# Other PSUM banks for the last group's products, and the first half chunk's products on VectorE

## What was changed

It gives seven kinds of PSUM jobs of the last feed-forward group five banks that the scan has used (two tiles of decays and the B bank), once the scan has ended. The residual plus beta of the last but one group is added by GpSimd into SBUF rather than by TensorE into PSUM. All four products of the first half chunk are VectorE's, which reads du from PSUM, so that du isn't copied to SBUF there. The decays of the second unit are issued ahead of the loop. VectorE takes over the first norm of the last four tiles from ScalarE; GpSimd computes their roots earlier. The offsets of the jobs are new.

```diff
-BEFORE = dict(TRANSPOSE=-24, PROJ_XA=-23, PROJ_XB=-22, SILU=-19, PROJ_DBL=-18, PROJ_DT=-16, SOFT=-14, POOL_SOFT=-12,
+BEFORE = dict(TRANSPOSE=-27, PROJ_XA=-23, PROJ_XB=-21, SILU=-19, PROJ_DBL=-18, PROJ_DT=-17, SOFT=-14, POOL_SOFT=-13,
               PROJ_Z=-13, PROJ_B=-7)
...
-LAST = dict(GATE0=-5, GATE1=0, OUT=2, STAT1=3, ROOT1=3, NORM1=5, X1T=7, MIX0=4, MIX=10, TABLE=8, HB=10, HA=13,
-            HA_ACT=14, SCORES=13, CHOOSE=13, CHOICE=14, KEEP=16, DVE_KEEP=15, SECOND=19, STAT2=20, ROOT2=32,
-            NORM2=21, ROOT3=33, NORM3=37, OUT3=31)
-NORM0 = 4
-LATE = 5
+LAST = dict(X1B=5, GATE0=-6, GATE1=0, OUT=4, STAT1=3, ROOT1=2, NORM1=4, X1T=6, MIX0=4, MIX=6, TABLE=10, HB=11, HA=13,
+            HA_ACT=13, SCORES=13, CHOOSE=11, CHOICE=17, KEEP=20, DVE_KEEP=21, SECOND=26, STAT2=23, ROOT2=33,
+            NORM2=26, ROOT3=37, NORM3=44, OUT3=24)
+LATE = 4
...
+LASTBANK = dict(HB=2, HA=3, scores=4, choice=5, MA=2, MB=4, Y=6)
...
 def on_dve(s):
-    return s % NG in DVE_N
+    return s < NG or s % NG in DVE_N
...
         banks = [ps(f"bank{i}", [P, 512]) for i in range(2)]
+        banks += [dec[i // 2][:, i % 2 * 512:i % 2 * 512 + 512] for i in range(4)] + [b_bank]
...
                 if i > 0:
                     pe.wait_ge(bank_free[b], i)
+                elif b >= 2:
+                    pe.wait_ge(scan_done, UNITS)
                 return banks[b]
...
                 pe.wait_ge(*freed("dbl", c))
                 if c == 0:
-                    pe.wait_ge(rep_copied, 2)
-                    pe.wait_ge(dve_prod, len(DVE_N))
+                    pe.wait_ge(dve_prod, NG)
...
                     mm(cols[i], ident[:, :], x1[:, t, :], start=i == 0, stop=False)
-                    if c < NC - 1:
+                    if c < NC - 2:
                         mm(cols[2 + i], ident[:, :], x1[:, t, :], start=False, stop=False)
                         mm(cols[2 + i], ones[0:1, :], beta[0:1, :], start=False, stop=False)
...
-            copy_first(dt_rep, dec[1], 0)
-            copy_first(du_rep, by_bank, 1)
+            copy_first()
+            decays(1, range(J))
             for q in range(2 * STEPS):
                 s, odd = q // 2, q % 2
-                if s + 1 < UNITS:
+                if 0 < s < UNITS - 1:
                     decays(s + 1, range(J // 2 * odd, J // 2 * (odd + 1)))
...
-                if q == NORM0:
-                    norm0(2)
...
-                if q == past(NC - 1, "NORM1"):
-                    a, b = FFN_TILES[NC - 1]
-                    pool.wait_ge(*freed("out", NC - 1))
-                    tt(x1b[:, :, :], x1[:, a:b, :], beta[:, :].unsqueeze(1).broadcast_to([P, b - a, DM]), ALU.add
-                       ).then_inc(x1b_ready, 1)
+                for c in (NC - 2, NC - 1):
+                    if q == past(c, "X1B"):
+                        a, b = FFN_TILES[c]
+                        pool.wait_ge(*freed("out", c))
+                        tt(x1b[:, a - TILES + 4:b - TILES + 4, :], x1[:, a:b, :],
+                           beta[:, :].unsqueeze(1).broadcast_to([P, b - a, DM]), ALU.add).then_inc(x1b_ready, 1)
...
+            norm0_statistics(2)
             copy_first_dbl()
             softplus_first(0)
             softplus_first(1)
-            norm0_statistics(2)
+            norm0(2)
             product_with_b(0)
             scan(0)
```

More of the change, by code:

```diff
@@ L48 @@
 TAIL = dict(wo=BLK * DM, w1=PATHS * PW + PW, w2=3 * DM, gamma=DM, beta=DM, pathsel=3 * P)
-BEFORE = dict(TRANSPOSE=-24, PROJ_XA=-23, PROJ_XB=-22, SILU=-19, PROJ_DBL=-18, PROJ_DT=-16, SOFT=-14, POOL_SOFT=-12,
+BEFORE = dict(TRANSPOSE=-27, PROJ_XA=-23, PROJ_XB=-21, SILU=-19, PROJ_DBL=-18, PROJ_DT=-17, SOFT=-14, POOL_SOFT=-13,
               PROJ_Z=-13, PROJ_B=-7)
-PAST = dict(GATE0=-4, GATE1=1, OUT=2, STAT1=3, ROOT1=5, NORM1=5, X1T=6, MIX=7, HB=13, HA=14, HA_ACT=14, SCORES=14,
-            CHOOSE=15, CHOICE=15, KEEP=18, DVE_KEEP=18, SECOND=21, STAT2=23, ROOT2=23, NORM2=24, ROOT3=25, NORM3=30,
-            OUT3=32)
@@ L59 @@
-NEAR = dict(GATE0=-5, GATE1=2, OUT=2, STAT1=4, ROOT1=2, NORM1=6, X1T=6, MIX=9, HB=11, HA=14, HA_ACT=14, SCORES=12,
-            CHOOSE=13, CHOICE=14, KEEP=18, DVE_KEEP=19, SECOND=22, STAT2=22, ROOT2=24, NORM2=29, ROOT3=30, NORM3=32,
-            OUT3=38)
-LAST = dict(GATE0=-5, GATE1=0, OUT=2, STAT1=3, ROOT1=3, NORM1=5, X1T=7, MIX0=4, MIX=10, TABLE=8, HB=10, HA=13,
-            HA_ACT=14, SCORES=13, CHOOSE=13, CHOICE=14, KEEP=16, DVE_KEEP=15, SECOND=19, STAT2=20, ROOT2=32,
-            NORM2=21, ROOT3=33, NORM3=37, OUT3=31)
@@ L65 @@
-NORM0 = 4
-LATE = 5
+PAST = dict(GATE0=-3, GATE1=2, OUT=3, STAT1=3, ROOT1=4, NORM1=5, X1T=6, MIX=7, HB=11, HA=14, HA_ACT=14, SCORES=14,
+            CHOOSE=15, CHOICE=15, KEEP=17, DVE_KEEP=17, SECOND=20, STAT2=24, ROOT2=23, NORM2=26, ROOT3=33, NORM3=34,
+            OUT3=34)
+NEAR = dict(X1B=9, GATE0=-5, GATE1=1, OUT=2, STAT1=4, ROOT1=5, NORM1=6, X1T=6, MIX=10, HB=11, HA=13, HA_ACT=14,
+            SCORES=12, CHOOSE=13, CHOICE=17, KEEP=19, DVE_KEEP=17, SECOND=21, STAT2=21, ROOT2=23, NORM2=26, ROOT3=28,
+            NORM3=37, OUT3=40)
@@ L67 @@
+LAST = dict(X1B=5, GATE0=-6, GATE1=0, OUT=4, STAT1=3, ROOT1=2, NORM1=4, X1T=6, MIX0=4, MIX=6, TABLE=10, HB=11, HA=13,
+            HA_ACT=13, SCORES=13, CHOOSE=11, CHOICE=17, KEEP=20, DVE_KEEP=21, SECOND=26, STAT2=23, ROOT2=33,
+            NORM2=26, ROOT3=37, NORM3=44, OUT3=24)
+LATE = 4
 STEPS = UNITS + 1 + max(LAST.values()) // 2
-BANK = dict(transpose=1, x=0, dbl=1, dt=0, z=0, out=1, x1t=1, mix=1, HB=1, HA=0, scores=1, choice=1, MA=1, MB=0, Y=0)
+LASTBANK = dict(HB=2, HA=3, scores=4, choice=5, MA=2, MB=4, Y=6)
@@ L69 @@
+BANK = dict(transpose=0, x=0, dbl=1, dt=0, z=0, out=1, x1t=1, mix=1, HB=1, HA=0, scores=1, choice=1, MA=1, MB=0, Y=0)
 PROLOGUE = [("transpose", 0, 0), ("xa", 0, 0), ("xb", 0, 1), ("dbl", 0, 0), ("transpose", 1, 1), ("x", 1, 0),
@@ L94, in bank_orders @@
             if name in ("x1t", "out") or c in FFNS and (name, c) != ("mix", NC - 1):
-                order.append((past(c, at), c, i, name, c, BANK[name]))
+                bank = LASTBANK.get(name, BANK[name]) if c == NC - 1 else BANK[name]
+                order.append((past(c, at), c, i, name, c, bank))
     order.sort()
-    return [[(name, c) for _, _, _, name, c, b in order if b == bank] for bank in range(2)]
+    return [[(name, c) for _, _, _, name, c, b in order if b == bank] for bank in range(7)]
 BANK_JOBS = bank_orders()
@@ L189, in build @@
         ident16 = sb("ident16", [P, P], bf16)
-        nb = [sb(f"nb{i}", [P, TILES]) for i in range(2)]
+        nb = sb("nb", [P, TILES])
         zeros = sb("zeros", [P, J])
@@ L214, in build @@
         xm = sb("xm", [P, 2, 2 * P])
-        x1b = sb("x1b", [P, 2, DM])
+        x1b = sb("x1b", [P, 4, DM])
         hid = sb("hid", [P, 2, 2 * P])
@@ L252, in build @@
         hn_ready = sem("hn_ready")
-        bank_full = [sem(f"bank_full{b}") for b in range(2)]
-        bank_free = [sem(f"bank_free{b}") for b in range(2)]
+        bank_full = [sem(f"bank_full{b}") for b in range(7)]
+        bank_free = [sem(f"bank_free{b}") for b in range(7)]
         bc_stored = sem("bc_stored")
@@ L276, in build @@
         x1_mixed = sem("x1_mixed")
-        nb_ready = [sem("nb_ready0"), sem("nb_ready3")]
+        nb_ready = sem("nb_ready")
         decay_done = sem("decay_done")
@@ L648, in second @@
                 pe.wait_ge(*freed("MB", c))
+                pe.wait_ge(*freed("choice", c))
                 for i in range(b - a):
@@ L745, in silu_x @@
                 last.then_inc(free_sem("x", c), 1)
[L747 to L755, removed]
-            def norm3(c):
-                act.wait_ge(nb_ready[1], FFNS.index(c) + 1)
-                normalise(3, FFN_TILES[c], lambda t: y_out[:, t, :], lambda t: s_[:, t, :]).then_inc(out_ready, 1)
+            def norm3(c):
+                act.wait_ge(nb_ready, FFNS.index(c) + 1)
+                for t in range(*FFN_TILES[c]):
+                    last = activate(y_out[:, t, :], s_[:, t, :], ACT.Identity, scale=rs[3][:, 0, t:t + 1],
+                                    bias=nb[:, t:t + 1])
+                last.then_inc(out_ready, 1)
             def copy_z(c):
@@ L802, in softplus_first, with copy_first @@
                 activate(packed(dtv, 0)[:, k, :], bank, ACT.Relu).then_inc(sp_relu, 1)
[L804 to L808, removed]
+            def copy_first():
+                act.wait_ge(rep_full, 1)
+                activate(replicas(dt_rep, 0)[:, :, 0, :], first_rep(dec[1]), ACT.Copy).then_inc(rep_copied, 1)
             def decays(s, segs):
@@ L973, in product_with_b @@
                 c, k, n = unit(s)
-                first = min(i for i in range(NG) if not on_dve(i))
-                if s % W == first:
+                first = min(i for i in range(NG) if i not in DVE_N)
+                if n == first:
                     pool.wait_ge(bc_loaded[c], 16 * NP)
-                if s == first:
-                    pool.wait_ge(rep_copied, 2)
-                if n == first and s > first:
```

(11 more changed lines are left out.)

## The program it belongs to

```python
h = layernorm(x) * norm_w + norm_b
x, z = split(h @ in_proj_w.T)
x = silu(causal_conv4(x) + conv_b)
dt, B, C = split(x @ x_proj_w.T, [64, 80])
dt = softplus(dt @ dt_proj_w.T + dt_proj_b)
h_t = exp(dt * A) * h_(t-1) + (dt * x) * B      # 256 x 16 states, a scan over tokens
y = sum_n(h_t * C) + x * D
x1 = layernorm(2 * x_in + y * silu(z) @ out_proj_w.T)

m = mix_kernel[0] * x1[t-1] + mix_kernel[1] * x1[t] + mix_kernel[2] * x1[t+1]
path = argmax(tanh(m @ Wo1 + bo1) @ Wo2 + bo2)   # of 9
c = (m @ W1[path] + b1[path]) @ W2[path] + b2[path]
out = layernorm(x1 + layernorm(x1 + c) * gamma + beta)
```

## Where the time went without the edit

| what | value |
|---|---|
| time, median of 3 runs | 206.02 us (205.62 to 207.3) |
| time of the profiled execution | 207.04 us |
| its span, slowest core (core 2) | 205.3 us |
| spans of the eight cores | 200.3 to 205.3 us |
| PE busy | 150.3 us (73%) |
| DVE busy | 142.2 us (69%) |
| ACT busy | 128.7 us (63%) |
| POOL busy | 127.3 us (62%) |
| last scan ends (timeline) | 171.87 us |
| last instruction ends (timeline) | 202.99 us |

### Profiler output for the unedited kernel

How to read it: one execution, slowest core, us unless ns; L and a number is a source line. 1 busy time by engine, 2 the same in 40 slices (tenths; PEclk the granted TensorE clock), 3 DMA queues, 4 the chain that set the end, 5 groups by cost and what they waited for, 6 DMA issues and landing times. The chain is left out here.

```text
span 205.3 us, 2611 instructions; the slowest of 8 cores (200.3 to 205.3 us)
## 1 busy us (share of the span) xinstructions
PE 150.3 (73%) x768; PEld 96.7 (47%) x768; DVE 142.2 (69%) x238; ACT 128.7 (63%) x313; POOL 127.3 (62%) x102
## 2 busy tenths in 40 slices
PE   7885929599492698482899769847799568986670
PEld 2475915366260265170465546612367344764260
DVE  4426724943899969799969689999957945515324
ACT  3444499992994668955485995367945695108321
POOL 0240795693789999989998967989863660100000
PEclk9997975757958559979557976985859955555555
DMA  4914510759774990094980033710010000100000
GB/s 66 293 49 125 117 37 11 184 131 216 169 178 124 183 211 3 6 198 117 191 191 1 3 105 90 135 32 0 0 29 0 0 2 0 29 0 0 2 26 26
DMA packets 10000, 16.82 MB, mean 82 GB/s; under 512 B 2017, under 2 KB 6785, under 8 KB 9986
## 3 DMA queue, kind: packets, MB, share of 16 engines
q1 hardware_dynamic: 9986, 16.65, 35.3%
HBM read 14.05 MB, written 2.60 MB: 81 GB/s over the span
## 5 line engine op out<-in xcount | busy, mean ns | idle before, releaser
L1185 DVE TENSOR_TENSOR_SCAN st<-dec,st 128x996 f32<-128x996 f32 (+2 forms) x40 | 74.2, 1861 | 10.7 <-ACT dec L827 10.4
L1005 POOL TENSOR_TENSOR yc<-st,bc_rep 128x992 f32<-128x992 f32 (+2 forms) x39 | 70.7, 1819 | 16.4 <-DVE st L1185 16.3
L827 ACT ACTIVATE dec<-dt_rep,head 128x248 f32<-128x248 f32 (+2 forms) x156 | 59.0, 422 | 12.3 <-DVE st L1185 12.2
L984 POOL TENSOR_TENSOR st<-du_rep,bc_rep 128x992 f32<-128x992 f32 (+2 forms) x20 | 38.5, 1926 | 1.9 <-DMA du_rep<-du_rows 1.9
L546 PE MATMUL by_bank<-yc,mid 128*32 128x248 f32 (+2 forms) x320 | 27.8, 437 | 13.5 <-POOL yc L1005 13.5
L455 PE MATMUL bank<-ht,wcx 128*128 128x248 f32 (+2 forms) x80 | 23.9, 471 | 0.7 <-ACT ht L731 0.7
L455 PEld LDWEIGHTS bank<-ht,wcx 128*128 128x128 f32 x80 | 19.1, 283 | 6.2 <-issue 3.5
L1168 DVE TENSOR_TENSOR st<-du_rep,by_bank 128x992 f32<-128x992 f32 (+2 forms) x18 | 18.2, 1013 | 3.4 <-DMA du_rep<-du_rows 3.4
L546 PEld LDWEIGHTS by_bank<-yc,mid 128*32 128x32 f32 x320 | 7.7, 123 | 27.0 <-POOL yc L1005 17.3
L836 ACT ACTIVATE rs<-mv,eps 128x2 f32<-128x2 f32 (+1 forms) x14 | 4.1, 291 | 15.3 <-DVE mv L1080 15.2
L1076 DVE BATCH_NORM_STATS2 bn<-bank 128x6 f32<-128x128 f32 x16 | 3.9, 282 | 11.6 <-PE bank L650 8.9
(11 more groups left out here) (140 smaller groups left out, 266.3 us busy)
## 6 DMA issues: line engine op xcount, KB each, us to landing
bc_rep<-bc_rows SPq DMA_DIRECT2D x12, 248.0 KB, 4.6
dt_rep<-dt_rows SPq DMA_DIRECT2D x24, 124.0 KB, 4.3
du_rep<-du_rows SPq DMA_DIRECT2D x24, 124.0 KB, 4.7
tail<-in_tail SPq DMA_DIRECT2D x1, 800.0 KB, 9.1
dt_rows<-dtv SPq DMA_DIRECT2D x6, 124.0 KB, 1.8
du_rows<-duv SPq DMA_DIRECT2D x6, 124.0 KB, 1.9
bc_rep<-bc_rows SPq DMA_DIRECT2D x4, 152.0 KB, 3.5
bc_rep<-bc_rows SPq DMA_DIRECT2D x4, 128.0 KB, 2.9
```

The lines of the kernel that those rows point to most:

```text
L827: last = activate(cols[:, j, 1:], times[:, j, :], ACT.Exp, scale=a_cols[:, J * k + j, n:n + 1])
L984: tt(segments(s)[:, :, 1:], replicas(du_rep, c)[:, :, k, :], bc_of(c)[:, 0, n, :].unsqueeze(1).broadcast_to([P, J, CH[c]]), ALU.mult).then ...
L1005: tt(products_of(s), segments(s)[:, :, 1:], bc_of(c)[:, 1, n, :].unsqueeze(1).broadcast_to([P, J, CH[c]]), ALU.mult).then_inc(cmul_done, 1)
L1185: nc.vector.tensor_tensor_scan(states, dec[s % 2][:, 0:size], states, 0.0, ALU.mult, ALU.add).then_inc(scan_done, 1)
```

## Measured

The kernel now needs 4.2% less time.

The changed kernel takes 197.33 us (median of 4 runs, 196.83 to 197.65). The kernel before, run on the same chip, takes 205.82 us (205.25 to 207.3). The ratio is 0.9575 with a 95% interval from 0.952 to 0.963, that is 8.7 us less.

The account below looks back on a forecast made before the run. The prediction took VectorE's scan to set the pace between the two ends, and a chain through all engines after the last scan. Sum: 206.0 - 2.5 (start) - 4.0 (end) = 199.5 us, range 196.5 to 203.5 us.

Parts of the forecast that it names:

- The chain at the end: After the last scan, a path through all engines: terms of 5.0 us together, less 1.0 us allowed, so 4.0 us net.
- waits that surface: At the end, 1.0 us allowed against the gains; the new order still puts the hidden matmuls ahead of the choice.
- The start gives 2.5 us, and the scan carries it to the end: First chunk: without the du copy and ScalarE's normalising, the next chunk's du rows arrive 2.5 us earlier, kept to scan's end.
- Two pairs of matmuls leave TensorE's queue: 2.0 us: Ahead of the last transpose: beta and residual matmuls of the group before leave TensorE's queue, about 2.0 us net for both.
- The scores' bias leaves the path: 1.2 us: At the end: the scores' bias matmuls (1.02 us) no longer wait for the hidden copy and leave the path, 1.2 us.
- Masks and keeping no longer wait: 1.0 us: At the end: masks skip the wait for a second choice copy, keeping the wait for the hidden copy; 1.0 us.
- The residual matmuls run ahead: 0.8 us: At the end: the last group's residual matmuls (1.23 us) run ahead, gaining 0.8 us.
- The middle stays as it is: Between the kernel's two ends, VectorE's scan sets the pace with unchanged work; no term in the sum.
- TensorE's B product and the softplus, both moved ahead, hold up the third and fourth scans: Way to a slower kernel: about 2.5 us held up, middle 2 us more, end returns only 2 us; 208.5 us.

## Looking back

### Why the prediction came true, and where its terms were off

The change takes 8.7 us off (205.82 to 197.33 us), and no single cause holds more than half of it in the runs. The largest block is the chain behind the last scan: at the same granted clock (0.50) it fell from 31.12 to 25.47 us, 5.65 us. Runs that put one part back give its sources: beta and residual matmuls of the group before ahead of the last transpose, 2.5 us of time (3.3 us of the chain); the shared PSUM banks, 1.6 us (2.1 us of the chain); the order of the earlier groups' jobs, 2.6 us, of which 1.7 us lie just ahead of the last scan and 0.9 us just behind it. The other block is the start: put back as a whole, with the old offsets of the jobs ahead of every chunk, it costs 3.3 us. These four make 10.0 us, which agrees with 8.7 us within what each is uncertain by (1.2 to 1.7 us). No run put back alone the normalising, the order of the last group's own jobs, or the other bank that the transposes have.

The forecast of 199.5 us was 2.2 us too slow. The chain at the end gave 5.65 us where 4.0 us were put, and the middle, put at nothing, gave 1.7 us just ahead of the last scan. Inside the end there was luck: 1.0 us expected at the masks didn't come, and the 1.0 us set aside for waits that surface covered it.

Point by point:

- *The start gives 2.5 us, and the scan carries it to the end.* The next chunk's du rows, which the scan waits for, came 3.8 us sooner behind the first scan (27.3 to 23.5 us). The scan carried part of that: from the first scan to the last it took 146.9 us before and 141.9 to 143.9 us in three kernels that share the new code up to there; less the 1.5 to 1.7 us by which the gap ahead of the last scan shrank, 1.5 to 3.4 us are left. So the size was near. The cause was right in part. The prediction laid it on a copy of du and on 1.63 us of normalising, both on ScalarE. Of the 3.8 us, 2.7 were gained by the time ScalarE began the next chunk's softplus; before, TensorE had stood idle for 3.57 us ahead of that chunk's projection to dt, B and C, until ScalarE's queue, with the copy of du in it, came to the job that frees its PSUM bank. With copy and products alone put back, 1.5 of these 2.7 us were lost again, yet the time moved by only 0.2 us. The normalising can't have held up the softplus by much in the trace of before: TensorE ended the dt projection at 35.29 us, and ScalarE took it up at 35.37. What the prediction didn't see is that a VectorE step on this path took 1.74 us beside a GpSimd multiply and takes 0.68 us since the jobs have moved apart. How the other 1.2 us ahead of the softplus divide between normalising, offsets and the place of the second unit's decays is open.
- *Two pairs of matmuls leave TensorE's queue: 2.0 us.* Right mechanism, too small: the step from the output projection to the last transpose fell by 2.9 us, and with the matmuls put back the chain grew by 3.3 us. The prediction took the 1.35 us of one tile twice and then cut 0.7 us without a reason.
- *The scores' bias leaves the path: 1.2 us.* 1.1 us in the trace.
- *Masks and keeping no longer wait: 1.0 us.* This step failed: the masks came 0.39 us later in their step, and the 0.26 us for which the second masks stood behind the hidden copy went, so that the two together cost 0.1 us. The masks don't need the second copy of the choice any more, but the new order puts the hidden copy (0.84 us) ahead of the first one on ScalarE's queue, and it waits for the hidden matmuls. The 1.0 us set aside for waits that surface was about the right amount, at this place.
- *The residual matmuls run ahead: 0.8 us.* 0.9 us, which is the 1.15 us of that step less the 0.26 us above.
- *The middle stays as it is.* It was left out of the sum and shouldn't have been. With the old order behind a chunk the kernel lost 2.6 us: VectorE stood 2.87 us (0.62 to 1.44 with the new order) waiting for scores whose choosing stands ahead of the last scan in its queue, which started 1.7 us later behind the one ahead of it, and the last output projection began 0.9 us later behind the last scan.
- *TensorE's B product and the softplus, both moved ahead, hold up the third and fourth scans* (the way to a slower kernel). The effect was there: the fourth scan ended 1.9 us later in the mean of the cores (38.3 against 36.4 us). It cost nothing that shows, because VectorE stands idle afterwards until the next chunk's rows arrive, and those came 3.3 us earlier. With the offsets ahead of a chunk alone put back, the fourth scan ended at 33.0 us, and the rows came no sooner (47.7 against 47.9 us).

### What to carry to other kernels

On engines that work through their queues in order, look at what stands ahead of the one job that the last chain needs: here eight matmuls for another group, a bank held by another job, and a choosing ahead of the last scan with what follows it were worth 1.6 to 2.6 us each. When buffers come free late in a kernel (here the scan's PSUM), give them to the jobs of the last group, where no other work hides a wait. Judge a delay by the event that the next stage waits for, not by the step that looks late: a scan that ended 1.9 us later cost nothing that shows, and the rows that came 3.3 us earlier paid.

### What the runs showed of the hardware

VectorE's elementwise step on two SBUF inputs (128x496, f32) took 0.68 us alone and 1.74 us while GpSimd ran a multiply from SBUF to SBUF. The Trainium skill, GPSIMD Engine Reference, section "1. Specifications", says that the SBUF interfaces are shared with VectorE, with contention for instructions that have two SBUF inputs; the traces agree, by these two numbers. A VectorE product with one of its two inputs in PSUM (128x608, f32) kept its time in the changed kernel: 0.76 us beside a GpSimd multiply, 0.79 us with GpSimd idle.

The same chain behind the last scan took 25.47 us on a core with TensorE's clock at 0.50 throughout, and 22.67 us on another core of the same run, where the clock was 0.87 and 0.70 in the first two stretches of 6 us and 0.50 after. A gain in this chain of less than 2.8 us can't be read from two cores without a look at that column.
